# Sharing expert weight loads between the last two batches of a routed q/k/v projection

## What was changed

The order of the 62 groups in the two empty rounds is new. Batch 14 first mixes experts 1 to 5 alone. Then experts 6 to 15 are mixed for batch 14 and batch 15 in turn, from one load. Last, batch 15 mixes its experts 0 to 5 alone, so its first expert is 6, whose product starts the sum. `TAIL_AT` gives the steps of the first 14 groups; the others follow two to a step from step 30 of round 16. Places in the count of mixed and added groups, the loads and the store of batch 14 follow the new order. Up to the last scan nothing changes.

```diff
--- before.py
+++ after.py
@@ -392,6 +392,8 @@
     GATE_AT = 23
     DTX_AT = (27, 28, 29, 29)
     SPLIT_EARLY = ((19, 21, 23, 25), (0, 2, 4, 8))
+    ALONE = 6
+    TAIL_AT = (2, 5, 6, 8, 9, 9, 11, 13, 17, 22, 25, 26, 29, 29)
 
     with ExitStack() as ctx:
         def sb(name, shape, dt=F32):
@@ -563,6 +565,21 @@
         first_group = {s: sum(PER_STEP[t] for t in order[:order.index(s)]) for s in range(STEPS)}
         assert sum(PER_STEP) == GROUPS
 
+        LAST, BEFORE = BATCH - 1, BATCH - 2
+        alone = [(BEFORE, g) for g in range(PER_STEP[QS] + PER_STEP[QS + 1], TJ * ALONE)]
+        joint = [(m, TJ * e + j) for e in range(ALONE, E) for m in (BEFORE, LAST) for j in range(TJ)]
+        rest = [(LAST, g) for g in range(TJ * ALONE)]
+        drained = alone + joint + rest
+        tail = {}
+        for n, (m, g) in enumerate(drained):
+            if n < len(TAIL_AT):
+                at = TAIL_AT[n]
+            else:
+                at = TAIL_AT[-1] + 1 + (n - len(TAIL_AT)) // TJ
+            tail.setdefault((BATCH + at // STEPS, at % STEPS), []).append((m, g))
+        assert max(tail) < (BATCH + 1, STEPS - 1)
+        stored_at = next(at for at in sorted(tail) if (LAST, 0) in tail[at])
+
         def real(m):
 
             return not isinstance(m, int) or 0 <= m < BATCH
@@ -582,10 +599,42 @@
             for b in range(BATCH - 2, BATCH + 2):
                 body(b, b % 2)
 
+        def slot_of(m, slot):
+            return m % 2 if isinstance(m, int) else slot
+
+        def both(m, g):
+            return isinstance(m, int) and m in (BEFORE, LAST) and g >= TJ * ALONE
+
+        def place(m, g):
+
+            if both(m, g):
+                return GROUPS * BEFORE + TJ * ALONE + 2 * (g - TJ * ALONE) - g % TJ + (TJ if m == LAST else 0)
+            if isinstance(m, int) and m == LAST:
+                return GROUPS * BATCH - TJ * ALONE + g
+            return GROUPS * m + g
+
+        def first_of(m):
+            return TJ * ALONE if isinstance(m, int) and m == LAST else 0
+
+        def last_of(m, e):
+            g = TJ * e + TJ - 1
+            return place(LAST, g) if both(m, g) else place(m, g)
+
+        def load_then(m, g):
+
+            e = g // TJ + 2
+            if g % TJ < TJ - 1 or both(m, g) and m == BEFORE:
+                return []
+            if both(m, g):
+                return [(BEFORE, e) if e < E else (LAST, e - E)]
+            return [(m, e)] if e < (ALONE if isinstance(m, int) and m == LAST else E) else []
+
         def groups_at(b, s):
 
             if s < 0:
                 b, s = b - 1, s + STEPS
+            if isinstance(b, int) and b >= BATCH:
+                return tail.get((b, s), [])
             m = b - 1 if s >= QS else b - 2
             return [(m, first_group[s] + i) for i in range(PER_STEP[s])] if real(m) else []
 
@@ -677,7 +726,7 @@
                 sp.dma_start(h1_scratch[row(m)].rearrange("o (j p) d -> (o p) j d", p=P), res[:]).then_inc(h1_stored, 16)
 
             def store_qkv(m, slot):
-                sp.wait_ge(added, GROUPS * (m + 1))
+                sp.wait_ge(added, place(m, TJ * ALONE - 1 if first_of(m) else GROUPS - 1) + 1)
                 if not isinstance(m, int):
                     sp.sem_inc(sp_idle, 1)
                 sp.dma_start(qkv_scratch[row(m)].rearrange("o (j p) n -> (o p) j n", p=P), qkv[:, slot])\
@@ -707,7 +756,7 @@
                     for k in range(4):
                         sp.wait_ge(split_stored[k], 32 * (2 * E // 4))
                 else:
-                    sp.wait_ge(mixed, GROUPS * m + TJ * (e - 1))
+                    sp.wait_ge(mixed, (last_of(m, e - 2) if e > 1 else last_of(m - 1, E + e - 2)) + 1)
                 sp.dma_start(e_hi[:, e % 2].rearrange("p k n -> p (k n)").bitcast(F32), whi_scratch[e]).then_inc(qw_loaded[e % 2], 16)
                 sp.dma_start(e_lo[:, e % 2].rearrange("p k n -> p (k n)").bitcast(F32), wlo_scratch[e]).then_inc(qw_loaded[e % 2], 16)
 
@@ -785,13 +834,15 @@
                             load_out(b, k)
                     if s == STEPS - 2 * BG and real(b + 1):
                         load_c(b + 1, 1 - slot, 0)
-                    if s == QS - 2 and real(b - 1):
+                    if s == QS - 2 and real(b - 1) and not first(b, BATCH):
                         load_expert(b - 1, 0)
                         load_expert(b - 1, 1)
                     for m, g in groups_at(b, s):
-                        if g % TJ == TJ - 1 and g < GROUPS - TJ * 2:
-                            load_expert(m, g // TJ + 2)
-                    if s == QS + 1 and real(b - 2):
+                        for following in load_then(m, g):
+                            load_expert(*following)
+                    if isinstance(b, int) and (b, s) == stored_at:
+                        store_qkv(BEFORE, BEFORE % 2)
+                    if s == QS + 1 and real(b - 2) and not first(b, BATCH):
                         store_qkv(b - 2, slot)
 
             load_hin(0)
@@ -1263,15 +1314,15 @@
             def add(m, slot, g):
 
                 e, j = g // TJ, g % TJ
-                if g == 0:
+                if g == first_of(m):
                     dve.wait_ge(w_ready, TJ * (m + 1))
                     after(dve, qkv_stored, 16 * (m - 1))
-                dve.wait_ge(mixed, GROUPS * m + g + 1)
-                if e == 0:
-                    V.tensor_scalar(qkv[:, slot, j], ps_q[:, g % 2, 0:W3], wl[:, slot, j, 0:1], None, ALU.mult)\
+                dve.wait_ge(mixed, place(m, g) + 1)
+                if e == first_of(m) // TJ:
+                    V.tensor_scalar(qkv[:, slot, j], ps_q[:, g % 2, 0:W3], wl[:, slot, j, e:e + 1], None, ALU.mult)\
                         .then_inc(added, 1)
                     return
-                dve.wait_ge(added, GROUPS * m + g - 1)
+                dve.wait_ge(added, place(m, (g - TJ) % GROUPS) + 1)
                 V.scalar_tensor_tensor(qkv[:, slot, j], ps_q[:, g % 2, 0:W3], wl[:, slot, j, e:e + 1], qkv[:, slot, j],
                                        ALU.mult, ALU.add).then_inc(added, 1)
 
@@ -1419,13 +1470,13 @@
                         if s == X_AT[i] + 3 and real(b + 2) and not first(b, -1):
                             convolve(b + 2, i, 1)
                     for m, g in ready[:-1]:
-                        add(m, slot if s <= QS else 1 - slot, g)
+                        add(m, slot_of(m, slot if s <= QS else 1 - slot), g)
                     if real(b):
                         scan(b, s)
                     if routing:
                         choose(b - 1, level)
                     for m, g in ready[-1:]:
-                        add(m, slot if s <= QS else 1 - slot, g)
+                        add(m, slot_of(m, slot if s <= QS else 1 - slot), g)
                     if routing:
                         choose(b - 1, level + 1)
                     if real(b):
@@ -1486,11 +1537,11 @@
             def mix(m, slot, g):
 
                 e, j = g // TJ, g % TJ
-                if g == 0:
+                if g == first_of(m):
                     pe.wait_ge(xlo_ready, TJ * (m + 1))
-                if j == 0:
+                if j == 0 and not (both(m, g) and m == LAST):
                     pe.wait_ge(qw_loaded[e % 2], 32 * (E // 2 * m + e // 2 + 1))
-                after(pe, added, GROUPS * m + g - 1)
+                after(pe, added, place(m, g) - 1)
                 first = True
                 for a, v in ((x_hi, e_hi), (x_hi, e_lo), (x_lo, e_hi)):
                     for k in range(KC):
@@ -1687,7 +1738,7 @@
                     if s == AFTER_CT and real(b + 1):
                         pe.wait_ge(ct_ready, b + 2)
                     for m, g in groups_at(b, s):
-                        mix(m, 1 - slot if s >= QS else slot, g)
+                        mix(m, slot_of(m, 1 - slot if s >= QS else slot), g)
                     for i in range(DI):
                         if s == OUT_AT[i] and real(b - 1):
                             project_out(b - 1, i)
```

## What the kernel has to compute

```python
h = tok(x)
h = h + mamba(layernorm(h))          # B=16, T=256, D=512, scan over T
# mixture of experts, E=16, H=128
x = layernorm(h).reshape(B * T, C)
logits = l2norm(x, -1) @ l2norm(sim_matrix, 0) - sigmoid(gates)
...
w = probs * (mask > 0)               # weight of each expert for each token
def mix(proj):                       # proj: E x 512 x 128
    pe = einsum('nc,ech->neh', x, proj)
    return einsum('ne,neh->nh', w, pe)
q, k, v = mix(q_proj), mix(k_proj), mix(v_proj)
...
```

## Baseline

| what | before |
|---|---|
| time, median of 3 runs (lowest to highest) | 3415.99 us (3415.31 to 3423.51) |
| the profiled execution: time / span | 3410.03 / 3408.3 us |
| TensorE busy, share of the span | 3015.8 us, 88% |
| VectorE busy, share of the span | 2855.3 us, 84% |
| TensorE busy in 2850 to 2900 us / 2900 to 2950 us | 38.64 / 39.16 us of 50 |
| VectorE busy in the same stretches | 10.51 / 11.13 us of 50 |
| DMA engines' busy share in them, rate | 0.77, 269 GB/s / 0.69, 254 GB/s |
| granted clock in them | 0.97 / 1.00 |

### Profiler output for the unedited kernel

The page is one execution under the profiler, slowest core; times in us unless marked ns, Lnnn a source line. Parts: engine busy times, 40 slices in busy tenths (PEclk is TensorE's granted clock), DMA queues, the critical chain, the costliest instruction groups (busy, mean ns, idle before and its releaser), DMA issues. The chain is left out here.

```text
span 3408.3 us, 56466 instructions
## 1 busy us (share of the span) xinstructions
PE 3015.8 (88%) x17449; PEld 2653.5 (78%) x17449; DVE 2855.3 (84%) x3294; ACT 2361.2 (69%) x4689; POOL 1916.8 (56%) x1172
## 2 busy tenths in 40 slices
PE   2545666999999999999999999999999988599998
PEld 2544545898889989898988989898988877577776
DVE  8937888999999999999999999999999852277776
ACT  5637888979797888878797888888797720033332
POOL 0013667767767767676767677676668530033333
PEclk9776878999999999999999999999999999899999
DMA  1263632666666566666666666666666577611111
GB/s 40 63 225 120 226 130 62 218 227 237 232 220 252 204 238 228 221 249 220 240 228 236 215 242 222 236 228 227 236 223 254 204 260 279 233 35 64 54 51 57
DMA packets 234495, 650.48 MB, mean 191 GB/s; under 512 B 18784, under 2 KB 110176, under 8 KB 233568
## 3 DMA queue, kind: packets, MB, share of 16 engines
q1 hardware_dynamic: 234208, 646.98, 53.9%
HBM read 590.03 MB, written 56.89 MB: 190 GB/s over the span
## 5 line engine op out<-in xcount | busy, mean ns | idle before, releaser
L851 POOL TENSOR_TENSOR la_y<-la_y,la_z 128x1024 f32<-128x1024 f32 x512 | 1238.8, 2422 | 743.2 <-DVE la_z L1259 735.7
L1249 DVE TENSOR_TENSOR_SCAN la_ps_d<-la_da,la_ps_d 128x1024 f32<-128x1024 f32 x512 | 1170.8, 2287 | 72.2 <-ACT la_da L1002 28.5
L1002 ACT ACTIVATE la_da<-la_dt,la_a 128x255 f32<-128x255 f32 x2048 | 870.3, 503 | 3.8 <-DVE la_ps_d L1249 3.2
L992 ACT ACTIVATE la_dts<-la_dtx_t,la_bc_tok 128x512 f32<-128x512 f32 x1024 | 683.2, 720 | 59.5 <-PE la_ps_d L1482 51.2
L1482 PE MATMUL la_ps_d<-la_ident,la_dts 128*128 128x128 f32 x4096 | 550.4, 279 | 108.6 <-DVE la_z L1259 73.7
L1259 DVE TENSOR_TENSOR la_z<-la_ps_d,la_c_all 128x1024 f32<-128x1024 f32 x512 | 623.7, 1218 | 20.4 <-POOL la_y L851 3.2
L1482 PEld LDWEIGHTS la_ps_d<-la_ident,la_dts 128*128 128x128 f32 x4096 | 483.6, 144 | 175.6 <-issue 97.6
L1506 PE MATMUL la_ps_p<-la_u_t,la_ring 128*128 128x256 f32 x2048 | 497.4, 392 | 25.1 <-DVE la_t L1288 17.9
L1497 PE MATMUL la_ps_q<-la_e_hi,la_x_hi 128*128 128x384 f32 x2048 | 484.7, 358 | 37.1 <-DMA la_e_lo<-wlo_scratch 27.4
L1506 PEld LDWEIGHTS la_ps_p<-la_u_t,la_ring 128*128 128x128 f32 x2048 | 393.3, 198 | 76.0 <-issue 25.1
L1275 DVE SCALAR_TENSOR_TENSOR la_qkv<-la_ps_q,la_wl,la_qkv 128x384 f32<-128x384 f32 x480 | 290.2, 604 | 189.2 <-PE la_ps_q L1497 187.9
(11 more groups left out here) (264 smaller groups left out, 3448.0 us busy)
## 6 DMA issues: line engine op xcount, KB each, us to landing
la_e_hi<-whi_scratch SPq DMA_DIRECT2D x256, 768.0 KB, 4.3
la_e_lo<-wlo_scratch SPq DMA_DIRECT2D x256, 768.0 KB, 5.9
la_ring<-in_w_in SPq DMA_DIRECT2D x128, 512.0 KB, 4.2
la_c_all<-c_scratch SPq DMA_DIRECT2D x128, 256.0 KB, 4.5
la_ring<-in_w_out SPq DMA_DIRECT2D x64, 512.0 KB, 5.5
whi_scratch<-la_e_hi SPq DMA_DIRECT2D x32, 384.0 KB, 2.3
wlo_scratch<-la_e_lo SPq DMA_DIRECT2D x32, 384.0 KB, 3.4
ff_h<-h_scratch SPq DMA_DIRECT2D x17, 512.0 KB, 3.6
```

Of the source, the lines that this page charges most:

```text
L851: G.tensor_tensor(y[:, ch], y[:, ch], z[:, s % 2], ALU.add).then_inc(y_added, 1)
L992: A.activation(dts[:, t % 2, j], dtx_t[:, j, half * HP:(half + 1) * HP], ACT.Copy, scale=bc_tok[:, slot, j, n:n + 1]).then_inc(dts_ready, 1)
L1002: A.activation(da[:, t % DA_SLOTS, i, 1:T], dt[:, slot, c, 1:T], ACT.Exp, scale=a_w[:, c, n:n + 1])\
L1249: V.tensor_tensor_scan(ps_d[:, s % 2], da[:, s % DA_SLOTS].rearrange("p i t -> p (i t)"), ps_d[:, s % 2], 0.0, ALU.mult, ALU.add).then_inc ...
```

## Timing with the edit

Change in run time: -0.69%.

The changed kernel takes 3395.36 us, median of 4 runs (3391.79 to 3399.89), beside 3415.77 us before (3415.31 to 3423.51): a ratio of 0.9931, with a 95% interval of 0.9916 to 0.9945. It is 20.4 us faster by the medians, 23.6 us by the ratio.

The account below looks back on a forecast made before the run. The prediction took TensorE's waits for weights past the last scan as the bound: 19 us of waits gone less 5 us new, minus 14 us, 15 us with the restarts, giving 3401 us, range 3394 to 3409.

Parts of the forecast that it names:

- The drain waits for weights, all of it is on the path: Past the last scan: TensorE waits for weights, 25.0 us in 24 turns, all on the path to the attention stage.
- In the shared part no wait is left: Experts shared by batches 14 and 15: four groups, 8.3 us, cover a load of about 5.3 us, so no wait stays.
- 18 to 20 us of DMA waits go: Over the drain: waits stay only for batch 15's last experts, about 5 us, and batch 14's, 2 us; 18 to 20 go.
- 4 to 6 us of new waits on batch 15's chain: Batch 15, residual to weights: TensorE waits 1 to 2 us each at second transpose, logits, their transpose and first sum.
- 0.1 us more for each restart: At turns after a gap in the drain: each restart costs some 0.1 us beyond the gap of about 1.05 us.
- The way to the other side: Batch 15's chain 25 us longer than nine groups cover, TensorE idles, then lower clock: kernel near 3428 us; slower had 0.04.

## Review

### Why the prediction was right in kind and short in size

A turn is one expert for one batch, two groups of 12 matmuls; the drain is the stretch from the end of the first gated product of batch 15, just behind the last scan, to the end of the last group. The main cause of the outcome is that the last two batches no longer wait for a load of expert weights at every turn. In the drain TensorE waited 27.0 us for weights in 25 gaps before, and 9.1 us in 6 gaps after; that is 17.9 of the 21.8 us by which the drain became shorter (187.3 to 165.4 us), and the whole kernel went from 3415.77 to 3395.36 us. With the new order but a load for every turn again, the kernel took 3427.4 us and waited 36.9 us for weights. With the old order and ten of 31 loads left out it took 3403.23 us, and the drain was 14.2 us shorter than before.

Point by point:

- *The drain waits for weights, all of it is on the path.* Right. The attention stage starts 18.5 us after the last group in both traces.
- *In the shared part no wait is left, as 8.3 us of matmuls stand against 5.3 us of loading.* Right in effect: TensorE was busy for 50.00 of 50 us there. The 5.3 us is the pace at which turns came, though, and not the length of a load: of the 25 loads that TensorE waited for, 16 were used 5.9 to 6.5 us after their issue and nine after 6.8 to 9.5 us. There are two buffers, and the load for a turn can start only when the turn before the last has ended; so it has one turn of the other buffer, 4.2 us, to hide behind, and about 2 us are left over for each such cycle of two turns, 1 us a turn. The DMA engines, at a share of 0.80, were not full. With half the bytes in ten turns a load landed 4.1 us after its issue in place of 6.2 us, and nearly all their waits went; by these two figures about 2 us of a load are not in its bytes (an estimate).
- *18 to 20 us of DMA waits go.* 17.9 us went. Close, with the parts shifted: batch 14 kept one wait of 2.9 us for the 2 us forecast, and batch 15's last turns five of 6.1 us together for 5.
- *4 to 6 us of new waits on batch 15's chain, from its residual to its routing weights.* This step failed in size. The new waits at the second transpose, the logits and their transpose came as forecast and measured 1.4, 1.3 and 0.6 us. The fourth, at the first sum of batch 15, did not come; 0.2 us were lost on a sum of batch 14 that VectorE took between its routing operations. That is 3.5 us in all; and 2.2 us that TensorE had waited for the first transpose before went away, which the sum had not counted. The net is 1.3 us where 5 stood. That most of the chain's 60 us were waits on the order was right: it took 33.0 us in the changed kernel, and 26.4 us with three loads and six groups fewer before batch 15's first group.
- *0.1 us more for each restart.* This step failed too, and by more: a turn between two waits costs 0.30 us more than one in a stream (4.46 against 4.16 us), 0.13 us in its first group and 0.17 us in its second, and the forecast had only the first. For 19 waits that is 5.7 us; 1 us stood in the sum for it. The rows before had it: the six turns 5.37 us apart had gaps of 0.92 us on average, which leaves 0.30 us over the 4.15 us of matmuls.
- The clock was left out of the sum, and cost about as much as in the kernel before: groups at the lower clock took some 2 us more, the projection 1.3 us less.

Put together: 17.9 for 19, less 1.3 for 5, plus 5.7 for 1, and the small rest make 21.8 us of drain for the 15 us forecast. The forecast of 3401 us for a measured 3395.36 us is short by 5.6 us; by the ratio, 0.9931 of 3415.77 us, the new time is 3392 us, which lies below the range of 3394 to 3409 us.

The way to the other side that was feared, a chain with 25 us more than the groups cover, did not come. It was real in kind: with three more experts shared and so six groups fewer behind the chain, the chain's waits rose from 3.5 to 9.8 us and ate what the loads saved (drain 166.1 against 165.4 us).

The Trainium skill, page "TensorE: Matmul & The Clock Gate", section "HAM oscillation — how this bites in real kernels", tells of a matmul kernel whose wait for each next slice of its right-hand operand sends the array back to its lower clock, and advises to do all slices of one output tile before waiting. The trace agrees in part: where two batches share a load the granted clock was 1.00 over 50 us, and in the last turns, with a wait before each, it was 0.89. The kernel before, with a wait at every turn too, was at 1.00 in one stretch and 0.97 in another, so here the waits for data themselves were the larger price.

### What to carry to other kernels

With two buffers that are loaded when released, and a load longer than a turn, a turn takes half of (its own work + the time from release to landing): in six turns of the kernel before half of 4.46 + 6.28 us, 5.37 us as measured, with the DMA engines at a share of 0.80. More work for one load removes such a wait in all turns that share it: ten loads fewer shortened the drain by 21.8 us where they were shared, and by 14.2 us where they were only left out. Price a wait with both its ends (here 1.05 us of gap and 0.30 us of lost overlap), and count the waits of the old order that vanish beside the new ones.

### What was not expected of the hardware

A load of 1.5 MB was mostly ready 5.9 to 6.5 us after its issue. Issued 4.2 us after the one before it, it was used after 7.2 to 8.4 us in the kernel with a load for every turn, and after 9.5 us once in the kernel before; but some loads issued 5 us or more behind the last took as long, for a reason that no run here shows. Gaps of much the same length had different sequels on TensorE: in the kernel after, the group behind a gap of 1.81 us ran at half speed for part of the time (3.21 us instead of 2.08), and the one behind 2.07 us took 3.74 us, while in the kernel before the groups behind gaps of 2.20 and 2.23 us took 2.19 and 2.21 us, and the one behind 2.00 us took 3.39 us. What decides it, no run here shows.
